# Eleven features of an embedding tower fetched row by row, by SP and by ACT, and a last chunk in another order

**Trace summary.** How to read it: one execution, slowest core, us unless ns; L and a number is a source line. 1 busy time by engine, 2 the same in 40 slices (tenths; PEclk the granted TensorE clock), 3 DMA queues, 4 the chain that set the end, 5 groups by cost and what they waited for, 6 DMA issues and landing times.

```text
span 564.7 us, 12503 instructions
## 1 busy us (share of the span) xinstructions
PE 519.3 (92%) x2691; PEld 484.6 (86%) x2691; DVE 303.9 (54%) x801; ACT 263.5 (47%) x763; POOL 401.5 (71%) x429
## 2 busy tenths in 40 slices
PE   1878999899999989999998999989999999999996
PEld 0767989799998989989898999979899898988894
DVE  4875546455453644546364554636555364655673
ACT  5885535344443534445343444425344453535461
POOL 6776777777777777777777777777777777777600
PEclk9998999999999999999999999999999999999998
DMA  6883222222222222222222222122121222222200
GB/s 186 266 262 98 54 54 56 57 55 54 59 54 54 58 54 54 55 56 53 56 55 53 53 57 55 52 59 53 52 57 54 54 53 59 53 54 57 52 2 1
DMA packets 27026, 37.84 MB, mean 67 GB/s; under 512 B 14551, under 2 KB 16359, under 8 KB 26983
## 3 DMA queue, kind: packets, MB, share of 16 engines
q0 software_dynamic: 13600, 27.88, 18.7%
q1 hardware_dynamic: 8295, 9.19, 5.4%
q10 hardware_dynamic: 5088, 0.33, 0.6%
HBM read 37.35 MB, written 0.01 MB: 66 GB/s over the span
## 4 chain that ended last, share of the span: by engine, by line
PE 58%; DMA 16%; issue 14%; POOL 7%; ACT 3%; DVE 1%; POOLq 1%; ACTq 0%; DVEq 0%; SPq 0%
DMA rows<-in_tbl_dram,idx 12%; PE gram L294 7%; PE acc L279 7%; POOL rows L238 7%; PE acc_x_turned L279 6%; PE acc_x_turned L264 6%; PE acc L280 6%; PE acc L281 6%; PE acc_x_turned L280 5%; PE acc_x_turned L281 5%; DMA arena<-in_w_dram 3%; PE misc L324 1%; ACT w_high L510 1%; PE acc_x_turned L313 1%; PE acc_x_turned L317 1%
## 5 line engine op out<-in xcount | busy, mean ns | idle before, releaser
L238 POOL DMA_INDIRECT rows<-in_tbl_dram,idx x425 | 401.3, 944 | 133.4 <-issue 110.1
L522 ACT ACTIVATE arena<-gram 32x108 f32<-32x108 f32 x504 | 126.6, 251 | 70.3 <-PE gram L294 60.2
L653 DVE TENSOR_TENSOR arena<-gram,arena 32x108 f32<-32x108 f32 x504 | 133.3, 264 | 28.6 <-ACT arena L522 23.1
L631 DVE TENSOR_TENSOR x_split<-acc_x_turned,x_split 128x512 fp32r<-128x512 f32 (+1 forms) x112 | 75.2, 671 | 126.6 <-ACT x_split L501 124.5
L501 ACT CAST x_split<-acc_x_turned 128x512 fp32r<-128x512 f32 (+1 forms) x112 | 63.9, 570 | 118.8 <-PE acc_x_turned L264 111.9
L264 PE MATMUL acc_x_turned<-ident,rows 128*128 128x128 f32 x425 | 75.5, 281 | 37.2 <-DMA rows<-in_tbl_dram,idx 27.5
L264 PEld LDWEIGHTS acc_x_turned<-ident,rows 128*128 128x128 f32 x425 | 54.7, 141 | 57.5 <-DMA rows<-in_tbl_dram,idx 28.6
L279 PE MATMUL acc_x_turned<-w_high,x_split 128*128 128x512 f32 x216 | 99.4, 460 | 1.6 <-DVE x_split L631 1.6
L279 PE MATMUL acc<-w_high,x_split 128*128 128x512 f32 x216 | 98.5, 456 | 0.9 <-DVE x_split L631 0.9
L280 PE MATMUL acc_x_turned<-w_low,x_split 128*128 128x512 f32 x216 | 87.4, 405 | 0.0
L281 PE MATMUL acc_x_turned<-w_high,x_split 128*128 128x512 f32 x216 | 86.8, 402 | 0.0
(11 more groups left out here) (91 smaller groups left out, 377.7 us busy)
## 6 DMA issues: line engine op xcount, KB each, us to landing
fetched_rows<-in_tbl_dram SPq DMA_DIRECT2D x896, 0.5 KB
arena<-in_w_dram SPq DMA_DIRECT2D x27, 256.0 KB, 3.7
rows<-in_tbl_dram,idx POOLq DMA_INDIRECT x425
packed<-in_dense_ctx_dram ACTq DMA_DIRECT2D x64, 2.0 KB
arena<-in_w_tail_dram SPq DMA_DIRECT2D x2, 256.0 KB, 4.3
arena<-in_W_top_dram SPq DMA_DIRECT2D x2, 256.0 KB, 4.1
arena<-in_w_tail_dram SPq DMA_DIRECT2D x1, 224.0 KB, 4.0
idx<-in_ids_dram ACTq DMA_DIRECT2D x14, 13.5 KB, 1.8
```

The lines of the kernel that those rows point to most:

```text
L238: nc.gpsimd.indirect_dma_start(rows[:, slot, :], None, t[f"tbl_{f}"], bass.IndirectOffsetOnAxis(ap=idx[par][:, f:f + 1], axis=0),).then_in ...
L522: nc.scalar.mul(d, banks[q % len(banks)][a:a + FP, :, 0, a:a + NF].rearrange("p t g -> p g t"), 0.5).then_inc(gram_half, 1)
L631: nc.vector.tensor_tensor(xs[par][:, 1, :, a:a + n], xt[:, 0:n, :].rearrange("p f s -> p s f"), xs[par][:, 0, :, a:a + n].bitcast(F32), AL ...
L653: ins = nc.vector.tensor_tensor(d, banks[q % len(banks)][a:a + FP, :, 1, a:a + NF].rearrange("p t g -> p g t"), d, ALU.add)
```

**Old kernel.**

- time, median of three: 563.43 us (563.27 to 564.84)
- the profiled execution: 566.53 us, span 564.7 us
- PE busy: 519.3 us (92%)
- POOL busy: 401.5 us (71%), 425 gathers
- DVE busy: 303.9 us (54%)
- ACT busy: 263.5 us (47%)
- granted clock of TensorE, mean: 0.994

**Task.**

```python
e = jnp.stack([tbl_0[ids[:, 0]], ..., tbl_26[ids[:, 26]]], axis=1)      # 2048 x 27 x 128
interactions = jnp.einsum('bfd,bgd->bfg', e, e)[:, _TRIU_I, _TRIU_J]     # 351 pairs
h = jnp.concatenate([e.reshape(B, -1), interactions, dense_ctx], axis=1) # 3823
h = jnp.maximum(h @ W_top1 + b_top1, 0.0)                                # 512
h = jnp.maximum(h @ W_top2 + b_top2, 0.0)                                # 256
y = h @ W_top3
```

**Change tried.** POOL leaves out the last feature in eleven chunks rather than seven. In nine of them (3, 4, 6, 7, 9, 10, 12, 14 and 15) SP fetches the rows, now into three buffers; in two (8 and 13) ACT does, three or four rows after each group of its own work. The ids are multiplied by the row's 512 bytes on DVE once, during the first chunk, and the row DMAs use these byte offsets on a table seen as bytes, 32 ids read into registers at a time instead of 16. SP no longer waits for a fetch to land before it begins the next; PE waits for the rows' own semaphore. PE, ACT and POOL have their chunks written out instead of looped, DVE keeps its loop. In the last chunk the last group of x is turned ahead of feature 16's matmuls and of the h1 transposes, one matmul feature moves from before the grams to behind them, the result of the chunk before is moved behind the pairs' low part, the bias matmul of the second layer is moved, and some transposes go to a bank of the grams instead of the shared one.

```diff
...
 FETCHED = NF - 1
-FETCH_FROM = 1
-FETCH_BUFFERS = 2
-FETCHES = NC // 2 - FETCH_FROM
-IDS_AT_ONCE = 16
-LAST_BUFFER = (FETCHES - 1) % FETCH_BUFFERS
-LAST_FILL = {2: 19, 4: 20, 5: 21, 6: 22}
+FETCH_CHUNKS = (3, 4, 6, 7, 9, 10, 12, 14, 15)
+FETCH_BUFFERS = 3
+FETCHES = len(FETCH_CHUNKS)
+ACT_CHUNKS = (8, 13)
+IDS_AT_ONCE = 32
+ROW_BYTES = 4 * P
+LAST_FILL = {2: 18, 3: 19, 5: 20, 6: 21}
 LAST_GROUPS = {1: 1, 3: 2, 6: 3}
...
                 if n >= FETCH_BUFFERS:
-                    earlier = 2 * (n - FETCH_BUFFERS + FETCH_FROM) + 1
-                    sp.wait_ge(x_turned, (earlier + 1) * NF)
+                    sp.wait_ge(x_turned, (FETCH_CHUNKS[n - FETCH_BUFFERS] + 1) * NF)
+                table = t[f"tbl_{FETCHED}"].rearrange("v d -> (v d)").bitcast(U8)
                 for r in range(0, P, IDS_AT_ONCE):
-                    _, rows_of = nc.values_load_multi_w_load_instructions(
+                    _, offsets = nc.values_load_multi_w_load_instructions(
                         fetch_ids[n:n + 1, r:r + IDS_AT_ONCE], engines=[mybir.EngineType.SP],
-                        min_val=0, max_val=t[f"tbl_{FETCHED}"].shape[0] - 1,
+                        min_val=0, max_val=(t[f"tbl_{FETCHED}"].shape[0] - 1) * ROW_BYTES,
                         skip_runtime_bounds_check_because="ids are row numbers of their tables")
-                    for i, row in enumerate(rows_of):
-                        sp.dma_start(fetched[r + i:r + i + 1, n % FETCH_BUFFERS, :],
-                                     t[f"tbl_{FETCHED}"][bass.ds(row, 1), :]).then_inc(fetched_rows[n], 16)
-                sp.wait_ge(fetched_rows[n], 16 * P)
-                sp.sem_inc(fetched_done, 1)
+                    for i, offset in enumerate(offsets):
+                        sp.dma_start(fetched[r + i:r + i + 1, n % FETCH_BUFFERS, :].bitcast(U8),
+                                     table[bass.ds(offset, ROW_BYTES)].rearrange("(o b) -> o b", o=1)).then_inc(fetched_rows[n], 16)
             sp.dma_start(idx[0][:, :], ids[0]).then_inc(idx_in[0], 16)
...
                     sp.dma_start(stage.rearrange("p (k n) -> p k n", n=H2), w2_tiles[k - NK]).then_inc(w_in[k % STAGE], 16)
+                if STAGE <= k < STAGE + FETCHES + len(ACT_CHUNKS):
+                    n = k - STAGE
+                    sp.dma_start(fetch_ids[n:n + 1, :], ids[(FETCH_CHUNKS + ACT_CHUNKS)[n], :, FETCHED].rearrange("(o p) -> o p", o=1),
+                                 allow_slow_non_contiguous=True).then_inc(fetch_ids_in, 16)
             sp.dma_start(b2[:, :], t["b_top2"].to_broadcast([P, H2])).then_inc(consts_in, 16)
             sp.dma_start(w3[:, :], t["W_top3"].to_broadcast([P, H2])).then_inc(consts_in, 16)
-            odd = t["ids"].rearrange("(m s p) f -> m s p f", s=2, p=P)
-            sp.dma_start(fetch_ids[:, :], odd[FETCH_FROM:, 1, :, FETCHED],
-                         allow_slow_non_contiguous=True).then_inc(fetch_ids_in, 16)
-            sp.wait_ge(fetch_ids_in, 16)
+            sp.wait_ge(offsets_done, 1)
             for n in range(FETCHES):
...
                 gathers(0, par, first=True)
-            with pool.Fori(FETCH_FROM, NC // 2) as m:
-                gathers(m, 0)
-                gathers(m, 1, but=(FETCHED,))
+            for c in range(2, NC):
+                gathers(c // 2, c % 2, but=(FETCHED,) if c in FETCH_CHUNKS + ACT_CHUNKS else ())
         @block.tensor
         def _(pe):
-            def turn(m, par, f, buffer=None):
-
-                slot, use = slot_of(par, f)
-                source = rows[:, slot, :]
-                if buffer is not None and par == 1 and f == FETCHED:
-                    pe.wait_ge(fetched_done, m - FETCH_FROM + 1)
-                    source = fetched[:, buffer, :]
-                elif buffer is not None and slot == slot_of(1, FETCHED)[0]:
-                    pe.wait_ge(gathered[slot], (m * (USES - 1) + FETCH_FROM + use + 1) * 16)
+            def turn(m, par, f):
+
+                c = 2 * m + par
+                if by_sp(c, f):
+                    n = FETCH_CHUNKS.index(c)
+                    pe.wait_ge(fetched_rows[n], 16 * P)
+                    source = fetched[:, n % FETCH_BUFFERS, :]
+                elif by_act(c, f):
+                    n = ACT_CHUNKS.index(c)
+                    pe.wait_ge(rows_by_act[n], 16 * P)
+                    source = fetched_by_act[:, n, :]
                 else:
-                    pe.wait_ge(gathered[slot], (m * USES + use + 1) * 16)
+                    slot, _ = slot_of(par, f)
+                    pe.wait_ge(gathered[slot], 16 * gathers_of_slot(slot, c, f))
+                    source = rows[:, slot, :]
                 if f % GROUP == 0 and not (isinstance(m, int) and m == 0 and par == 0 and f == 0):
...
                 nc.tensor.transpose(xt[:, f % GROUP, :], source, ident[:, :]).then_inc(x_turned, 1)
-            def turn_group(m, par, g, buffer=None):
+            def turn_group(m, par, g):
                 for f in features(g):
-                    turn(m, par, f, buffer)
+                    turn(m, par, f)
             def fc1(m, par, fs, first=False):
...
                 pe.wait_ge(pack_first, 1)
-                pe.wait_ge(y_done, c)
                 nc.tensor.transpose(xt[:, 0, :], packed[:, 0:P], ident[:, :]).then_inc(pair_first, 1)
-                pe.wait_ge(h1_done, c)
-                nc.tensor.matmul(acc[1 - par][:, 0:H2], ident[:, :], b2[:, :], start=True, stop=False)
                 pe.wait_ge(pack_done, c + 1)
...
                 for k in range(1, KT):
-                    tr = nc.tensor.transpose(misc_turn[:, k, :], packed[:, k * P:(k + 1) * P], ident[:, :])
+                    tr = nc.tensor.transpose(spare[:, k, :], packed[:, k * P:(k + 1) * P], ident[:, :])
                 tr.then_inc(pair_turned, 1)
...
                 bank = bank[:, 0:H2]
+                pe.wait_ge(h1_done, c)
+                nc.tensor.matmul(bank, ident[:, :], b2[:, :], start=True, stop=False)
                 pe.wait_ge(relu_first, 1)
...
                 for k in range(half, 2 * half):
-                    tr = nc.tensor.transpose(misc_turn[:, k, :], h1[:, k * P:(k + 1) * P], ident[:, :])
+                    tr = nc.tensor.transpose(spare[:, k, :], h1[:, k * P:(k + 1) * P], ident[:, :])
                 tr.then_inc(h1_turned, 1)
...
                     if q in LAST_GROUPS:
-                        turn_group(m, 1, LAST_GROUPS[q], buffer=LAST_BUFFER)
+                        turn_group(m, 1, LAST_GROUPS[q])
                     if q == 2:
...
                 fc1(m, 1, [8, 9])
-                turn_group(m, 1, 4, buffer=LAST_BUFFER)
+                turn_group(m, 1, 4)
                 fc1(m, 1, [10, 11, 12])
...
                 fc1(m, 1, [13, 14, 15])
-                turn_group(m, 1, 5, buffer=LAST_BUFFER)
+                turn_group(m, 1, 5)
                 fc1_pairs(m, 0, c - 1)
+                turn_group(m, 1, 6)
                 fc1(m, 1, [16])
                 turn_h1(c - 1)
-                turn_group(m, 1, 6, buffer=LAST_BUFFER)
-                fc1(m, 1, [17, 18])
+                fc1(m, 1, [17])
                 pe.wait_ge(x_low, NC * NG)
...
                         fc1(m, 1, [LAST_FILL[q]])
-                fc1(m, 1, [23, 24, 25])
+                fc1(m, 1, [22, 23, 24, 25])
                 last_pairs(m, 1, c)
...
             chunk(0, 1, first=True)
-            with pe.Fori(0, (FETCHES - 1) // FETCH_BUFFERS) as k:
-                for buffer in range(FETCH_BUFFERS):
-                    for par in range(2):
-                        chunk(k * FETCH_BUFFERS + (FETCH_FROM + buffer), par, buffer=buffer)
-            chunk(NC // 2 - 1, 0, buffer=LAST_BUFFER)
+            for c in range(2, NC - 1):
+                chunk(c // 2, c % 2)
             last_chunk()
...
         def _(act):
+            def fetches():
+
+                table = t[f"tbl_{FETCHED}"].rearrange("v d -> (v d)").bitcast(U8)
+                for n in range(len(ACT_CHUNKS)):
+                    for r in range(P):
+                        if r % IDS_AT_ONCE == 0:
+                            if n == 0 and r == 0:
+                                act.wait_ge(offsets_done, 1)
+                            _, offsets = nc.values_load_multi_w_load_instructions(
+                                fetch_ids[FETCHES + n:FETCHES + n + 1, r:r + IDS_AT_ONCE], engines=[mybir.EngineType.Activation],
+                                min_val=0, max_val=(t[f"tbl_{FETCHED}"].shape[0] - 1) * ROW_BYTES,
+                                skip_runtime_bounds_check_because="ids are row numbers of their tables")
+                        act.dma_start(fetched_by_act[r:r + 1, n, :].bitcast(U8),
+                                      table[bass.ds(offsets[r % IDS_AT_ONCE], ROW_BYTES)].rearrange("(o b) -> o b", o=1)
+                                      ).then_inc(rows_by_act[n], 16)
+                        yield
+
+            row_by_row = fetches()
+
...
                         relu1(1 - par, c - 1)
```

(48 more changed lines are left out.)

**Effect.** New time over old: 0.9939, so faster.

The change takes 561.22 us (median of eight, 558.94 to 562.26) beside 564.70 us for the kernel before on the same chip (median of eight, 563.27 to 566.63): ratio 0.9939, 95% interval 0.9922 to 0.9956. It is faster by 3.4 us (2.5 to 4.4), about half of the 6.4 us that were forecast.

A forecast was written before the change was run, and what follows sets the result against it. The prediction took POOL's number of gathers to set the pace in the steady part. It summed 5.0 + 1.2 + 0.5 = 6.7 us saved, some of it lost to ACT, to 557.0 us, range 553.5 to 570.

The forecast's parts named there:

- Four gathers fewer on POOL: Steady part, 100 to 500 us: one gather costs 1.25 us, so leaving out four more saves 5.0 us.
- The step that failed: ACT's DMA issues, 24 a chunk, 10.6 us, fall mostly into idle time; nothing taken for small stalls.
- The price taken for one row: On ACT, one DMA issue costs 0.44 us, with 3 or 4 of them a group.
- SP's pace: Nine fetches on SP need 0.415 us a row against 0.489; thought just enough, else the kernel ends near 641 us.
- 1.2 + 0.5 us: Last chunk: grams start about 1.2 us sooner; the result and a second DVE operation leave the chain, perhaps 0.5 us.

**Why the prediction was right in its direction and wrong in its size.**

The forecast was 557.0 us, 6.4 us faster than before. The kernel became 3.4 us faster (561.22 us, ratio 0.9939, 0.9922 to 0.9956). Two errors of opposite sign stand in that: measured alone, the fetches gave 1.2 us instead of 5.0 and the last chunk 2.3 instead of 1.7.

**Main cause.** Four gathers fewer on POOL (one feature is left out in eleven chunks instead of seven) are worth the forecast 4 x 1.25 = 5.0 us only if nothing holds POOL up, and ACT's share of the fetching did. Reading 32 ids into ACT's registers takes 2.16 us. Two of the eight loads fell behind a chunk's sixth group of seven, where ACT also issues the dense loads (1.77 us), an id load (0.46 us) and four rows (1.47 us; 1.75, 0.43 and 1.76 us at the second place). ACT was then away from its own work for 5.6 and 5.8 us, PE waited 2.48 and 2.20 us for the relu whose result it turns next, PE's clock fell to 0.50 and 0.51 over the 3.4 us behind, and slots came free so late that POOL lost 3.75 us. With the ids read 24 at a time, so that the loads fall behind other groups, the kernel took 558.47 us, 0.9878 of before (0.9853 to 0.9904): some 3.5 us came back, with everything else in place. Of its 6.9 us, the 2.3 that the last chunk measured alone leave 4.6 for the four gathers, near the 5.0 of the forecast. Those waits of POOL were gone, and the mean granted clock, 0.987 to 0.996 in all eight executions of the change, was 0.999 or 1.000 in all four of that kernel. The fetches alone, with the last chunk of before, were worth 1.2 us (0.9979, 0.9961 to 0.9998) instead of 5.0.

**The step that failed** is the sentence that ACT's issues lie "mostly into idle time, as ACT is busy 47%; I take nothing for small stalls". For all of it the forecast took some 0.3 us off its sum; the fetches fell short by 3.8. The price taken for one row, 0.44 us, was high enough (1.21 to 1.76 us for four). What was left out was the register load of 2.16 us, as long as six or seven rows, and that issue work counts where it stands: an average of busy time over the span says nothing about the one group in which ACT has two other sets of issues. The trace of before had that place: in chunk 10 the four dense issues and the id load fill 375.01 to 377.4 us, and the next piece of ACT's own work starts 0.1 us later, released by PE:

```profile
377.49 0.59 ACT L501 CAST x_split<-acc_x_turned 128x512 fp32r<-128x512 f32 x1 [2.13 <-PE acc_x_turned L264]
```

So ACT had next to nothing free there. Four rows on top made PE wait for the relu once in 400 us, for 1.0 us, when the ids were read 24 at a time; four rows and a load of ids made it wait 2.48 and 2.20 us.

**SP's pace** was the named risk, and here the judgement held. Nine fetches needed 0.415 us a row; a row of 0.489 us became one of 0.396 us, loads of 32 ids included, and SP was done at 502 us.

**A rival account of the small gain**, that PE (92% busy before) was full and could use no more rows, did not hold. With the ids read 24 at a time the kernel is faster by another 3.5 us, and PE still waits 10.8 us for rows between 100 and 500 us.

**The last chunk** was taken at 1.2 + 0.5 us. In the two traces the stretch from the last pair matmuls of the chunk before to the final copy became 3.16 us shorter, in three parts. The grams start 0.99 us sooner after those matmuls (4.08 to 3.09 us), the adds and drains behind them are 0.60 us shorter (11.07 to 10.47 us), both near the forecast. The third part was missing from the forecast: 1.57 us less from the transposes on (11.50 to 9.93 us). Before, PE waited 2.24 us for the packed pairs, and its clock was 0.57 over the next 4 us, with matmuls of 512 columns starting 0.43 us apart instead of 0.24; after, with one feature's matmuls moved into that wait, it is 1.05 us and the clock stays at 1.00. The matmuls from there to the last of the pairs' start within 2.28 us instead of 3.77, which is 1.49 of the 1.57 us. The new last chunk alone, with the fetches back at seven features by SP, measured 0.9959 (0.9945 to 0.9973), 2.3 us, so the 3.16 us of one pair of traces are at the upper end of what holds on average. Among the executions whose mean granted clock was 0.999 or 1.000 it was 1.75 us (five against three of before): the two parts that were forecast had about the right size, and the third comes with the fall of the clock, which not every execution of before has.

**What to carry to other kernels.**

Work that an idle engine is to issue for another has to be laid out by place, not by share: add up all issues and register loads between two pieces of that engine's own work, and compare the sum with the wait that ends there. Where a periodic extra (here a load every 32 rows) meets a periodic schedule (24 rows in each chunk of seven groups), see in which slots the two coincide; another period can move it out of the bad slot, here at no cost that showed. Price a stall of PE at more than its length where a trace of the kernel shows the clock falling behind one: behind the waits of 2.2 to 2.5 us here the next matmuls ran at half the clock.

**What the runs showed of the hardware.**

Reading ids into registers is dear: on ACT 2.15 to 2.26 us for 32, 1.67 to 1.79 us for 24, 0.72 to 0.84 us for 8, and on SP in the kernel before 1.13 to 1.40 us for 16. That is, as an estimate from these four, about 60 ns an id on top of some 0.25 us. The Trainium skill, page "DMA: Bandwidth & Descriptors", section "Latency and other measured facts", gives such a load a floor of about 600 ns; the smallest here, 723 ns, agrees with that, and the loads of 32 in the change, 2.16 us, are over three and a half times as much.

After waits of 2.20 to 2.48 us PE's granted clock fell to half, behind the relu (the change, and the fetches alone), behind packed pairs (before, and the fetches alone) and behind late rows (the fetches alone, and the kernel in which POOL gathers in ACT's place); after the 1.05 us of the new last chunk it did not, nor after a wait of 1.82 us for rows in the kernel with the new last chunk alone. No length of a wait follows from this: in the first chunk before, among several shorter waits, the clock fell to 0.50 behind one of 1.64 us. The Trainium skill, page "TensorE: Matmul & The Clock Gate", section "What's actually happening", says that the clock follows how busy PE has been of late and has two levels; the trace of the change agrees, with 1.00 up to the end of the wait of 2.48 us, 0.50 in the 3.4 us from 183.2 us on and 1.00 again after that.
